# Causal attention with split fp32 products: activations of three token groups and the probabilities of tiles 3 and 7 turned through DRAM and VectorE instead of on TensorE

## The edit

TensorE no longer turns the input of groups 1, 2 and 3 in batches 1 to 3, and of group 3 in batch 0. Instead the normed pair is stored to DRAM (xn_scratch), loaded with its 32x32 blocks exchanged into the place of xt_lo, turned by VectorE into the place of xt_hi, scaled by ScalarE back into the place of xt_lo, and split there by VectorE. The probabilities of tiles 3 and 7 take the way that tiles 8 to 14 took already. Pairs are normed in another order (2, 3, 4, 0, 1, 5, 6, 7), as the space of the next batch comes free. TensorE's batches are written out instead of looped, and ScalarE's last norm of the attention comes after the first four hidden products of the first feed-forward group.

```diff
-    FAR = range(2 * GROUP, TILES - 1)
+    FAR = [(t, c) for t in range(TILES) for c in range(chunks(t)) if (t in (GROUP - 1, 2 * GROUP - 1) or 2 * GROUP <= t < TILES - 1)]
+    xn_scratch = nc.dram_tensor("xn_scratch", [B * S, D], F32, kind="Internal").ap()
...
+        unrounded = ExitStack()
+        xt_a = sb("xt_a", [P, DC, S], F32, unrounded)
+        xt_b = sb("xt_b", [P, DC, S], F32, unrounded)
+        unrounded.close()
         xt_hi = sb("xt_hi", [P, DC, S], F32R, stage01)
         xt_lo = sb("xt_lo", [P, DC, S], F32R, stage01)
...
+        IN_WINDOW = (GROUP - 1, 2 * GROUP - 1)
...
+        FIRST_ORDER = (0, 1, 2, 3, 6, 7, 4, 5)
+        ORDER = (2, 3, 4, 0, 1, 5, 6, 7)
+        FIRST_PE_GROUPS = 3
+
+        def in_dram(first, g):
+            return g >= (FIRST_PE_GROUPS if first else 1)
...
+            def store_xn(b, pair, first=False):
+                sp.wait_ge(x_normed, normed_before(b, pair, first) + 1)
+                sp.dma_start(pair_rows(xn_scratch, b, pair), x_pair(pair, first)).then_inc(xn_stored, DMA)
...
+            def load_xq(b, g, parts=range(DC)):
+                rows_of = xn_scratch[bass.ds(b * S + g * (GROUP * P), GROUP * P), :].rearrange("(t j) (c q i) -> q j c t i", j=LANES, q=QUADRANTS, i=LANES)
+                for c in parts:
+                    for q in range(QUADRANTS):
+                        sp.dma_start(xt_b[q * LANES:(q + 1) * LANES, c, columns(g)].rearrange("j (t i) -> j t i", i=LANES),
+                                     rows_of[q][:, c]).then_inc(xq_loaded[g], DMA)
...
+                if t >= PEELED and not last:
+                    if t == 7:
+                        load_pair(sp, b + 1, 2)
+                    if t == TILES - 1:
+                        sp.wait_ge(scores_ready, b * CHUNKS + CHUNKS)
+                        load_xq(b + 1, 1)
...
+                if t == 2 and before:
+                    store_xn(b, 6)
+                    load_xq(b, 2)
+                if t == 5:
+                    sp.wait_ge(xn_stored, stored_with(b, 7) * DMA)
+                    load_xq(b, 3)
...
+            def turn_xq(b, g, c):
+                dve.wait_ge(xq_loaded[g], (b + 1 if g == GROUPS - 1 else b) * (DC * LOADS))
+                dve.transpose(xt_a[:, c, columns(g)], xt_b[:, c, columns(g)]).then_inc(xq_turned, 1)
+
+            def split_xq(b, g, c):
+                n = (b * GROUPS + g) * XUNITS + c + 1
+                dve.wait_ge(affine_ready, 1 + n)
+                dve.tensor_copy(xt_hi[:, c, columns(g)], xt_b[:, c, columns(g)]).then_inc(xt_hi_ready, 1)
+                dve.wait_ge(xt_hi_ready, n)
+                dve.tensor_tensor(xt_lo[:, c, columns(g)], xt_b[:, c, columns(g)], xt_hi[:, c, columns(g)],
+                                  ALU.subtract).then_inc(xt_ready, 1)
...
                 if t == TILES - 1 and not last:
+                    for part in range(DC):
+                        turn_xq(b + 1, 1, part)
                     split_x(b + 1, 0, 3)
...
                 if more and k == 2:
-                    split_x(b, g + 1, 3)
                     split_v(b, GROUP * (g + 1))
+                    if g + 2 == GROUPS - 1:
+                        for part in range(DC):
+                            turn_xq(b, g + 2, part)
+                        for part in range(DC):
+                            split_xq(b, g + 2, part)
                     split_g(b, g + 1)
-                    for j in range(1, GROUP):
+                    window = range(chunks(t + 1)) if t + 1 in IN_WINDOW else ()
+                    for c in window:
+                        turn_probs(b, t + 1, c)
+                    split_v(b, GROUP * (g + 1) + 1)
+                    for c in window:
+                        split_probs(b, t + 1, c)
+                    for j in range(2, GROUP):
+                        if g == 0 and before:
+                            for part in (2 * j - 4, 2 * j - 3):
+                                turn_xq(b, 2, part)
                         split_v(b, GROUP * (g + 1) + j)
...
-                if t != TILES - 1:
+                if t != TILES - 1 and t not in IN_WINDOW:
                     turn_probs(b, t, 0)
-                if more and k == 0:
-                    turn_x(b, g + 1, 0)
+                on_pe = not before and not in_dram(True, g + 1)
+                if on_pe and k == 0:
+                    turn_x(b, g + 1, 0, first=True)
...
                 if more and k == 2:
+                    if in_dram(not before, g + 1):
+                        pe.wait_ge(xt_ready, 1 + (b * GROUPS + g + 2) * XUNITS)
                     project_v(b, GROUP * (g + 1))
                     project_g(b, g + 1)
...
-            with pe.Fori(0, B - 1) as b:
+            for b in range(B - 1):
                 batch(b, False)
...
             norm_behind(B - 1, TILES - 2)
-            norm_behind(B - 1, TILES - 1)
-            with act.Fori(0, NG - 1) as i:
+            group(0, False, behind=True)
+            with act.Fori(1, NG - 1) as i:
                 group(i, False)
```

More of the change, by code:

```diff
@@ L169, in attention_mlp @@
         x_loaded = [sem(f"x_loaded{i}") for i in range(2)]
+        x_early_loaded = [sem(f"x_early_loaded{i}") for i in range(2)]
         x_normed = sem("x_normed")
+        xn_stored = sem("xn_stored")
+        xq_loaded = [sem(f"xq_loaded{g}") for g in range(GROUPS)]
+        xq_turned = sem("xq_turned")
         x_turned = sem("x_turned")
@@ L381, in p_rows, with normed_before, loaded_with, stored_with @@
             return p_scratch[at:at + P * width(t, c)]
+        EARLY = (6, 7)
+        FIRST_ORDER = (0, 1, 2, 3, 6, 7, 4, 5)
[3 more added lines that the diff above has]
+            return g >= (FIRST_PE_GROUPS if first else 1)
+        def normed_before(b, pair, first):
+            return FIRST_ORDER.index(pair) if first else b * PAIRS + ORDER.index(pair)
+        def loaded_with(b, pair, first):
+            return len(EARLY) + pair + 1 if first else b * PAIRS + ORDER.index(pair) + 1
+        def stored_with(b, pair):
+            return b * 6 + pair
+        def turned_before(b, g, u, first):
+            return g * XUNITS + u if first else (FIRST_PE_GROUPS - 1) * XUNITS + b * XUNITS + u
+        def dram_groups_before(b, g):
+            return b * 3 + g
+        def x_pair(pair, first):
+            if first and pair in EARLY:
+                at = 2 * (pair - EARLY[0])
+                return xt_a[:, at:at + 2, 3 * GROUP * P:4 * GROUP * P]
+            return xin[:]
+        def pair_rows(dram, b, pair):
+            return dram[bass.ds(b * S + 2 * pair * P, 2 * P), :].rearrange("(s p) d -> p s d", p=P)
+        def columns(g):
+            return slice(GROUP * g * P, GROUP * (g + 1) * P)
+        def load_pair(engine, b, pair):
+            for slot in range(2):
+                engine.dma_start(xin[:, slot, :], x[bass.ds(b * S + (2 * pair + slot) * P, P), :]).then_inc(x_loaded[slot], DMA)
+        def pair_at(b, t, first, last):
+            if first:
+                pair = {0: 3, 1: 6, 2: 7, 3: 4, 4: 5}.get(t)
+                return None if pair is None else (b, pair, True)
+            if t < PEELED:
+                pair = {1: 6, 3: 7}.get(t)
+                return None if pair is None else (b, pair, False)
+            pair = {7: 2, 9: 3, 10: 4, 12: 0}.get(t)
+            return None if pair is None or last else (b + 1, pair, False)
+        def at_middle(t, first):
+            return t == 7 or t == 3 and first
+        def at_projection(t, first):
+            return t == 2 and first
+        def at_end(t, first):
+            return t in (0, 1, 4, 9, 10, 12) or t == 3 and not first
         block = whole.enter_context(nc.Block())
@@ L395, in _ @@
                 sp.sem_inc(s, 1)
+            for s in x_loaded:
+                sp.sem_inc(s, len(EARLY) * DMA)
+            sp.sem_inc(xn_stored, 5 * DMA)
+            sp.sem_inc(xq_turned, 3 * DC)
             weights = [w.rearrange("(c p) n -> p c n", p=P) for w in (wq_t, wk_t, wv_t, wo)]
@@ L431, in tile @@
                 sp.dma_start(tok[:, slot, :], x[bass.ds(b * S + t * P, P), :]).then_inc(res_loaded[slot], DMA)
[L432 to L436, removed]
+                if t < PEELED and before:
+                    if t == 0:
+                        store_xn(b, 5)
+                        next_pair(b, 6, behind=5)
+                    if t == 3:
+                        next_pair(b, 7, behind=6)
+                    if t == 5:
+                        store_xn(b, 7)
+                if not before:
+                    if t == 1:
+                        sp.wait_ge(fold_done, DC)
+                        for n in EARLY:
+                            sp.dma_start(x_pair(n, True), pair_rows(x, 0, n)).then_inc(x_early_loaded[n - EARLY[0]], DMA)
+                    if t == 3:
+                        store_xn(b, 6, first=True)
+                    if t == 4:
+                        store_xn(b, 7, first=True)
+                if t >= PEELED and not last:
```

(152 more changed lines are left out.)

93 lines of the change are left out of this document (56 added, 37 removed).

## What the kernel has to compute

```python
# x: (4, 2048, 512); D = KEY = 512; one head
xn = (x - mean) / sqrt(var + 1e-5) * gamma + beta
q, k, v = xn @ wq, xn @ wk, xn @ wv
scores = q @ k.T / sqrt(512), causal mask, softmax
x1 = layernorm(x + (x + attn @ v @ wo))
h = silu(silu(x1 @ w1.T) @ w3.T) @ w2.T          # top-2 of 8 gates, routed
out = layernorm(x1 + (x1 + routed h))            # rows 0..7 collect the scattered sums
```

## Baseline

| | before |
|---|---|
| median of 3 runs | 1636.56 us (1636.28 to 1636.81) |
| the profiled execution | 1635.72 us, span 1633.9 us |
| TensorE matmul busy (PE) | 1615.7 us, 99% |
| VectorE busy (DVE) | 885.7 us, 54% |
| ScalarE busy (ACT) | 681.0 us, 42% |
| DMA engines | 365,766 packets, 136.64 MB, most under 512 B |
| granted TensorE clock | 1.0 in every slice |

### Its profile

How to read it: one execution, slowest core, us unless ns; L and a number is a source line. 1 busy time by engine, 2 the same in 40 slices (tenths; PEclk the granted TensorE clock), 3 DMA queues, 4 the chain that set the end, 5 groups by cost and what they waited for, 6 DMA issues and landing times.

```text
span 1633.9 us, 23601 instructions
## 1 busy us (share of the span) xinstructions
PE 1615.7 (99%) x7591; PEld 1335.6 (82%) x7591; DVE 885.7 (54%) x2296; ACT 681.0 (42%) x1301; POOL 283.8 (17%) x491
## 2 busy tenths in 40 slices
PE   9999999999999999999999999999999999999998
PEld 7888888888888888888888888888878888888886
DVE  5564645565364555455455545545565656556563
ACT  5443433353343344343333434343344444444442
POOL 1120201121120112121101212010131221212211
PEclk9999999999999999999999999999999999999999
DMA  4111625321154432123535123253664313223100
GB/s 161 59 61 52 155 76 139 100 94 56 60 136 104 113 94 95 54 91 107 134 85 123 61 76 104 78 138 97 157 133 63 51 26 51 37 40 51 26 0 8
DMA packets 365766, 136.64 MB, mean 84 GB/s; under 512 B 317008, under 2 KB 321104, under 8 KB 365664
## 3 DMA queue, kind: packets, MB, share of 16 engines
q1 hardware_dynamic: 354768, 116.48, 28.5%
q10 hardware_dynamic: 10896, 18.90, 3.6%
HBM read 79.73 MB, written 55.59 MB: 83 GB/s over the span
## 4 chain that ended last, share of the span: by engine, by line
PE 80%; issue 10%; DVE 4%; ACT 2%; POOL 2%; DMA 1%; ACTq 0%; POOLq 0%; SPq 0%; DVEq 0%
PE psum L351 25%; PE psum L353 25%; PE psum L352 25%; PE psum L1326 1%; PE psum L1262 1%; PE psum L1437 1%; PE psum L1436 1%; POOL rstd L512 1%; PE psum L1445 1%; PE psum L1444 1%; DVE pt_lo L934 1%; ACT affine L625 1%; ACT tok L641 0%; DMA raw<-in_wk_t 0%; DVE xt_hi L915 0%
## 5 line engine op out<-in xcount | busy, mean ns | idle before, releaser
L351 PE MATMUL psum<-xt_hi,g_hi 128*128 128x512 f32 (+3 forms) x640 | 237.5, 371 | 0.4 <-DVE g_lo L923 0.4
L353 PE MATMUL psum<-xt_lo,g_hi 128*128 128x512 f32 (+3 forms) x640 | 229.6, 359 | 0.0
L352 PE MATMUL psum<-xt_hi,g_lo 128*128 128x512 f32 (+3 forms) x640 | 229.3, 358 | 0.0
L351 PE MATMUL psum<-v_hi,pt_hi 128*128 128x512 f32 x544 | 220.8, 406 | 6.2 <-DVE pt_lo L934 3.9
L353 PE MATMUL psum<-v_lo,pt_hi 128*128 128x512 f32 x544 | 212.8, 391 | 0.0
L352 PE MATMUL psum<-v_hi,pt_lo 128*128 128x512 f32 x544 | 212.7, 391 | 0.0
L509 POOL TENSOR_TENSOR var_eps<-meanvar,eps 128x2 f32<-128x2 f32 (+1 forms) x97 | 18.9, 195 | 1005.4 <-DVE meanvar L901 1004.3
L946 DVE TENSOR_REDUCE rowmax<-psum 128x1 f32<-128x512 f32 (+3 forms) x160 | 97.1, 608 | 149.1 <-PE psum L353 147.7
L820 ACT ACTIVATE act_f<-psum 128x512 f32<-128x512 f32 x128 | 76.7, 599 | 199.7 <-PE psum L353 199.1
L641 ACT ACTIVATE tok<-tok,shift,rstd 128x512 f32<-128x512 f32 x128 | 97.5, 809 | 104.1 <-POOL shift L514 103.8
L590 POOL TENSOR_TENSOR expo<-euler,shifted 128x32 f32<-128x32 f32 x16 | 86.9, 5429 | 282.1 <-DVE shifted L1163 282.1
(11 more groups left out here) (149 smaller groups left out, 3400.6 us busy)
## 6 DMA issues: line engine op xcount, KB each, us to landing
xin<-in_x ACTq DMA_DIRECT2D x64, 256.0 KB, 2.8
tok<-in_x SPq DMA_DIRECT2D x64, 256.0 KB, 2.7
x_scratch<-tok SPq DMA_DIRECT2D x64, 256.0 KB, 2.2
out_dram<-tok SPq DMA_DIRECT2D x64, 256.0 KB, 2.3
p_scratch<-probs SPq DMA_DIRECT2D x64, 256.0 KB, 2.0
probs<-p_scratch SPq DMA_DIRECT2D x256, 64.0 KB, 2.5
x_in<-x_scratch SPq DMA_DIRECT2D x64, 256.0 KB, 4.3
p_scratch<-probs SPq DMA_DIRECT2D x16, 192.0 KB, 1.9
```

The costliest lines, as they stand in the source:

```text
L351: pe.matmul(o, ws, ms, start=first, stop=False, skip_group_check=True)
L352: pe.matmul(o, w_lo, ms, start=False, stop=False, skip_group_check=True)
L353: return pe.matmul(o, ws, m_lo_, start=False, stop=last, skip_group_check=True)
```

## Forecast, written ahead of the run

The prediction took TensorE to bound the kernel, busy in 1615.7 of 1633.9 us; -22.9 for units, +3 for new waits and -0.5 for the rest gave 1616 us, range 1611 to 1628.

## On the chip

The kernel now needs 1.2% less time.

| | before | after |
|---|---|---|
| median | 1636.68 us (1636.28 to 1636.86) | 1617.22 us (1615.09 to 1618.00) |
| ratio after / before | | 0.9879, interval 0.9862 to 0.9896 |
| the profiled execution | 1635.72 us, span 1633.9 us | 1616.48 us, span 1614.6 us |
| TensorE busy, matmuls | 1615.7 us, 7591 | 1591.1 us, 7383 |
| VectorE busy | 885.7 us | 915.0 us |

The change took 19.5 us, 1.2%. TensorE has 208 matmuls fewer, 52 units of four, as counted. Its idle time rose from 18.2 us (1633.9 less 1615.7) to 23.5 us (1614.6 less 1591.1). These are its waits in the changed kernel: engine, line, what it waited for, us in total, times, the longest. They answer to the earlier trace rows.

What follows compares the result with a forecast made beforehand.

Steps and rivals of the forecast that it cites:

- the units: On TensorE's stream: 52 units of four 128x128 turns go, at about 0.44 us each, a gain of 22.9 us.
- The loop: Removing TensorE's batch loop: it can give little, since TensorE's idle time is 18.2 us in all.
- The batch's end and tile 6: Tile 6: 7 us of VectorE work under 11 us of projections; batch-end 1 MB load, 4.3 us, under 16 us attention.
- New waits: Work added on VectorE and the queues: most of it hidden, with about 3 us of new waits.
- The rest: Everything beside units and new waits, such as the loop's removal and ScalarE's new order: a gain of 0.5 us.
- The strongest way to the other side: VectorE stalled by late loads behind the probabilities' own: 16 stalls of 2 us, 32 us, time 1646 us; slower 0.07.

## Review

### Why the prediction was right, and which of its terms were not

**The cause.** The kernel became 19.5 us faster in the main because 208 turns of 128x128, 52 units of four, left the stream of TensorE, which is busy 99% of the time at the full clock: they were worth 22.9 us. ScalarE's new order at the end of the attention gave 3.1 us more, and new waits of TensorE behind a crowded issue queue, with a spell of low clock, took some 9 us back. A unit held TensorE for 0.44 us: from its start to the second product behind it 0.67 us pass where a product alone takes 0.23. The kernel before:

```profile
203.00 0.60 PE L1262 MATMUL psum<-ident,xin 128*128 128x128 f32 x4
203.35 0.48 PE L351 MATMUL psum<-v_hi,pt_hi 128*128 128x512 f32 x1
203.67 0.40 PE L352 MATMUL psum<-v_hi,pt_lo 128*128 128x512 f32 x1
```

With as many idle units put back into the changed kernel, for which nobody waits, the time rose from 1617.2 to 1631.0 us, and in the two batches where that run's waits were allowed for, a unit cost 0.41 and 0.44 us. The 9 us between 13.8 and 22.9 are for the most part waits of the changed kernel and a spell of low clock, which that run was spared. The prediction counted the units and priced them rightly.

**The loop.** Its removal was said to give little. The kernel before with TensorE's batches written out, nothing else, took 1636.19 us against 1636.13 us. Right.

**The batch's end and tile 6.** The prediction held that the load of 1 MB at the batch's end would land under the 16 us of attention that are left, and that turns and splits of input ahead of the split of g in tile 6 would be covered. Right: VectorE was never idle in front of a turn of input (0.0 us over forty), and TensorE had no wait there. But the load was priced too low. The 4.3 us taken for it are those of one transfer of 256 KB, and four such make 1 MB; in the changed kernel the 16 issues alone took 10.1 us at the end of the first looped batch. It was covered with less to spare than was thought.

**New waits: 3 us predicted, 8.4 us and a spell of low clock measured.** This term was mis-sized. Three waits of TensorE on the split of v, 2.46, 1.53 and 1.73 us, are new, 5.7 us in all, and so are two of 1.35 and 1.34 us on the residual behind it, 2.7 us. Against these 8.4 us, 1.4 us of the small waits that the kernel before had within its batches are gone, so 7.0 us remain. A run whose batches are the same code, with ScalarE's order at the end put back, had 7.9 us of the same waits.

The prediction looked at the new loads where they feed the projections and not at what else was on the queue that issues them. In tile 2 of each of the last three batches SyncE issued 16 loads of input for 8.8 to 9.7 us, 0.55 to 0.60 us each, where a transfer of plain rows takes 0.33 us, and the store of tile 3's probabilities was issued only 10 to 11 us after they were there. The kernel before shows that price already, for four loads of the same kind on SyncE's queue, 0.64 us each:

```profile
170.35 2.56 SPq L416 DMA_DIRECT2D probs<-p_scratch  x4
```

VectorE, which works in order, stood in front of the load of those probabilities, with the split of v behind it. With the probabilities issued first, the time fell from 1617.2 to 1609.0 us, with no wait on the split of v and 1.75 us left of those on the residual. With the probabilities of tiles 3 and 7 left to TensorE it was 1612.3 us: so that part of the change, as it was queued, cost 5 us where its 12 units were counted as a gain of 5.3.

Part of it is the clock. Behind the wait of 2.46 us the granted clock was 0.58 over 4 us: products 0.43 us apart, the lower level of 1.2 GHz, and 1.7 us lost. By the Trainium skill, "TensorE: Matmul & The Clock Gate", section "What's actually happening", the clock knows only the half and the full rate; the trace agrees, with 0.43 and 0.23 us between products and nothing lasting between. Of the four executions of the changed kernel, three had a mean clock of 0.997 or 0.998 and took 1616.5 to 1618.0 us; the one at 1.000 took 1615.1 us. Where the other two lost theirs is not on record. The prediction had no term for it.

**The rest: 0.5 us predicted, 3.1 us measured.** This term was mis-sized too, and the other way. ScalarE's order at the end of the attention (a chunk of tile 15's probabilities ahead of one norm, the last norm behind the first hidden products) took away three waits of TensorE, 1.36, 0.49 and 1.48 us less the 0.25 us that stay. The stretch from the products of tile 15 of the last batch to the end, from which no unit left, became 3.4 us shorter, and with ScalarE's old order put back the waits were there again, at 1.28, 0.48 and 1.47 us, and the time was 1620.3 us. The prediction took the waits by their sum over the kernel and dismissed them as small; their places would have shown that three of them stand exactly where the new order acts.

**The sum.** The prediction was -22.9 + 3 - 0.5 = -20.4 us, and 1616 us. The terms as measured are -22.9 for the units, +7.0 for waits within the batches, +0.3 at the start, +1.7 for the clock and -3.1 at the end: -17.0 us, against 19.3 us between the two spans. So the forecast of 1616 us beside the measured 1617.2 us owes something to errors that went against each other. The 2.3 us that are not placed lie in the looped batches, which are 1.0, 0.5 and 0.8 us shorter than their units, waits and clock say. Two of the batches with idle units, which wait for nothing, were 1.0 and 0.8 us shorter than those of before at like waits, so it may lie in what real units wait for within less time than the trace shows as idle; no run tested that.

**The strongest way to the other side** was that the input's loads would land behind those of the probabilities, with VectorE in front of late ones in sixteen places of 2 us, 32 us in all. It came the other way round: the probabilities were late, behind the input. VectorE stood in front of them 21 times for 29.6 us (before once, 1.1 us), but only at one place in each of three batches did it hold up TensorE.

### What to carry to other kernels

Work taken from a full engine is worth its full time only while no other chain is close behind; look for the chain whose length does not depend on that engine (here the issues of SyncE) and ask what it holds back once the engine arrives sooner. When loads are added to a queue, read the issue time of one of them and add up what stands behind them: order the queue by who is waited for first, not by where the code reads best. And list waits by their place, not only by their sum, before a reordering is called worthless.

### What the runs showed of the hardware

The issue of a DMA can be the long part. Each load of 64 KB in 128-byte pieces held SyncE 0.55 to 0.63 us (8.8 to 10.1 us for 16) and landed 2.3 us later, so a set of 16 held the queue four times as long as one of them took to land; 256 KB in plain rows held it 0.33 to 0.35 us. The Trainium skill, "DMA: Bandwidth & Descriptors", section "Issuing engines are not separate DMA queues", says that the time on the sequencer to start a DMA is usually small beside the transfer. For plain rows the trace agrees (0.33 us against 2.4 to 3.0 us to landing in the changed kernel); for a set of 16 of these loads it does not, and here the measurement decides: moving the set behind one store and its four loads was worth 8 us.

A wait of TensorE of 1.5 to 2.7 us can be enough for the clock to fall, and is not always. Falls stood behind waits of 2.46 us (granted 0.58 over the next 4 us) and of 2.73 us (granted 0.50), and once behind 1.47 us with one of 0.48 us some 2 us earlier. Behind 2.20, 1.73 and 1.53 us there was none, nor in the kernel before behind 1.48 us with one of 0.49 us at the same distance. So the length of the wait alone does not decide, and a chain that makes TensorE wait can cost more than the wait.
